# Four edits to the order of instructions inside software-pipelined loops of a graph network kernel

## The chip, the cores and the metric

The kernel runs on one core of one Trainium2 chip. The metric is the device time of one execution in microseconds (us), the median of several runs. A core has TensorE (PE, matrix products), VectorE (DVE), ScalarE (ACT), GpSimd (POOL, here used to issue indirect DMAs) and SyncE (SP, here used to issue all other DMAs). Each works through its own list of instructions in order, and the lists are tied together by semaphores.

## The reference

100000 nodes with 128 features and 50000 edges go through four layers, each followed by a sum with its input and a layer norm:

```
x = _layernorm(x + _L0_gnn_ref(x, src, dst, edge_weight, W, b))                 # 3 hops of a weighted sparse product,
                                                                                # [x, Ax, AAx, AAAx] @ W + b
x = _layernorm(x + _L1_gnn_ref(x, edge_index, edge_attr_48, u, batch0, ...))    # sum, max and mean of edge attributes
                                                                                # per node, then a 2-layer MLP, + x
x = _layernorm(x + _L2_gnn_ref(x, edge_index, Wq, bq, Wk, bk, Wv, bv, ...))     # attention over edges, 2 heads, + skip
x = _layernorm(x + _L3_gnn_ref(x, edge_weight, src, dst))                       # (x + 3 * A x) / 4
```

Most nodes have no edge that ends at them, and for these the whole network is row by row: norm(x W0), MLP, norm, skip product, norm.

## The kernel before

Rows are worked in groups of 512 (four tiles of 128), and each buffer has four slots, so four groups are in flight. 200 groups cover the nodes, 100 groups the edges. After a sorting prologue come these stages:

- **N0**: 12 iterations of 4 slots, 48 groups of nodes alone.
- **EI**: 25 iterations, 100 groups of nodes, and with each one a group of the first hop over the edges.
- **N2**: 13 iterations, 52 groups of nodes, and with each one two half steps of the second hop.
- **s**: 25 iterations, 100 groups of edge sources: third hop, attribute sums, and the same three norms and the MLP for the gathered rows.
- then d (edge targets), attention, and the last layer, whose code the diff doesn't touch.

Each engine's program for a stage is one call of `steps(engine, n, (stage, lag), ...)`. It loops over iterations and slots, and in each turn issues the listed stages in the listed order, each for the group that is `lag` turns old. So the order in the list is the order in the engine's queue, and the lags say which group each stage works on. Nothing else orders the work but semaphores: `ready` waits until a producer has done this group, `reuse` until a buffer's last reader is done, `prior` until the previous group was done (for the eight PSUM banks, which have one slot each).

What one node group goes through, with its engine and the line by which the profile names it:

- SP loads xT (L508), queued behind the stores of older groups' results.
- TensorE `chain_a`: bias (L898) and x W0 (L887; for s also L892) into bank bT1. Semaphore mm1.
- ScalarE `square0` (L1085), VectorE `power0` (sum of squares, ln1vr, L1650), ScalarE `std0` (L1096), VectorE `norm1` (reciprocal L1659, product L1662, writes x1).
- TensorE `chain_b1` turns x1 (L844), ScalarE `x1_out` copies it to SBUF (L1077), TensorE `chain_b2` is the hidden layer (L928), ScalarE `relu` (L1141), TensorE `chain_c` the second layer (bias L898, then L942).
- VectorE `layer2` (L1723) writes t2, ScalarE `square1`, VectorE `power1` (ln2vr), ScalarE `std1`, VectorE `norm2` (L1659, L1662, from t and ln2rs; writes x2).
- TensorE `chain_d1` turns x2 (L844), ScalarE `x2_out`, TensorE `chain_d2` (L980), ScalarE `square2`, VectorE `power2` (ln3vr), ScalarE `std2`, VectorE `norm3` (ln3rs, L1662). SP stores the result.
- A hop adds: POOL gathers rows (L645), VectorE `z_weigh` (L1672), TensorE `z_turn` (L844 from gat), VectorE `z_scan` (L1691), and for the first two hops `z_back` on TensorE and `z_rows` on ScalarE.
- Stage s adds `x_turn` on TensorE (turns the gathered source rows, L844) and `x_src` on ScalarE (copies them to xT, L1077), which chain_a of the same group waits for, and `attr_scan` and `attr_mean` on VectorE (L1762, L1764, L1769).

TensorE's order in one turn of a node stage is b1 (lag 1), a (0), [z_turn (2)], b2 (1), d1 (3), c (2), [z_back], d2 (3). d1 stands ahead of c, so the second layer of one group waits in the queue for the turn of an older group's x2. ScalarE's order is square0, std0, [z_rows], x2_out (3), relu (1), square1 (2), std1 (2), x1_out (0), square2 (3), std2 (3). SP's is load xT (0), store x1 (2), stores of the hop, store of the result (4), load of the row of flags.

Of the kernel before, what the change touches and what calls it, by code (L numbers as in the profile page):

```python
# [40 lines left out]
def gnn_kernel(nc, x_fm, x_rows, src_g, dst_g, dnext_g, src_flat, dst_flat, w_flat, attr_fm,  # L41
# [3 lines left out]
    EI = E_PAD // (SL * G)  # L45
# [8 lines left out]
    N2 = -(-EI // 2)  # L54
    N0 = NI - EI - N2
# [13 lines left out]
    with ctx:  # L69
# [199 lines left out]
        def at(eng, name, s, count):  # L269

            count = count + BASE.get(name, 0)
            if isinstance(count, int) and count <= 0:
                return
            eng.wait_ge(S(name, s), count if by_slot(name) else count * SL + (s + 1 - SL))
            if eng.engine == mybir.EngineType.SP:

                eng.sem_inc(S("go_sp"), 1)
# [36 lines left out]
        def half(stage, e):  # L314

            def one(i, s):
                zi = i * 2 + s // 2
                if not isinstance(i, int) or zi < EI:
                    stage(zi, (2 * s + e) % SL)
            return one  # L320
# [8 lines left out]
        def steps(eng, n, *stages, unrolled=False, peeled=0):  # L329

            def iteration(i):
                for s in range(SL):
                    for stage, lag in stages:
                        back = (s - lag) // SL
                        if not isinstance(i, int) or 0 <= i + back < n:
                            stage(i + back, (s - lag) % SL)

            most = max(lag for _, lag in stages)  # L340
            apart = 2 if most else 1
            for i in range(apart):
                iteration(i)
            if unrolled:
                for i in range(apart, n - peeled):
                    iteration(i)
            elif n - peeled > apart:
                with eng.Fori(apart, n - peeled) as i:
                    iteration(i)
            for i in range(max(apart, n - peeled), n + -(-most // SL)):  # L350
                iteration(i)
# [14 lines left out]
        def seq(k, i):  # L366
            return i + k * EI
# [403 lines left out]
        def _(pe):  # L771
# [75 lines left out]
            def z_turn(k):  # L847

                def stage(i, s):
                    if k == 4:  # L850
                        at(pe, "gathered", s, (seq(4, i) + 1) * 64)
                        prior(pe, "att_src", s, i)
                    else:
                        ready(pe, "weighted", s, seq(min(k, 3), i))
                        prior(pe, "scanned", s, seq(min(k, 3), i))
                    turn(bIN, [gat[s][:, t, 0:P] for t in range(T)]).then_inc(S("turned", s), 1)
                return stage
# [126 lines left out]
            def of(kind, stage, first=0):  # L984
                return lambda i, s: stage(kind, i + first, s)

            def node(first):
# [15 lines left out]
            all_slots(pe, "x2T", NI)  # L1003

            steps(pe, EI, (of("s", chain_b1), 2), (of("s", chain_a), 1), (of("s", chain_b2), 2),
                  (of("s", chain_d1), 4), (z_turn(2), 0), (x_turn, 0), (of("s", chain_c), 3), (of("s", chain_d2), 4))
            all_slots(pe, "x2T", NI + EI)
            all_slots(pe, "x_src", EI)
            all_slots(pe, "scanned", 3 * EI)
# [58 lines left out]
        def _(act):  # L1068
# [10 lines left out]
            def square(kind, k, first=0):  # L1079

                def stage(i, s):
                    c = li(kind, k, i + first)
                    ready(act, ["mm1", "t2", "skip", "fin_sum"][k], s, i if k == 3 else c)
                    at(act, f"variance{k}", (s + 2) % SL, c + s // 2)
                    act.activation(sq[k % 3][s % 2], [bT1, t2[s], bSK, t2[s]][k][:, :, :], ACT.Square  # L1085
                                   ).then_inc(S(f"squared{k}", s), 1)
                return stage

            def std(kind, k, first=0):

                def stage(i, s):
                    c = li(kind, k, i + first)
                    vr, sd, _, _ = lns[k]
                    ready(act, f"variance{k}", s, c)
                    last = kind == "node" and k == 2
                    act.activation(sd[s][:, :], vr[s][:, :], ACT.Sqrt, bias=(eps4c if last else epsc)[:, :],  # L1096
                                   scale=(VAR4 if last else 1.0) / P).then_inc(S(f"deviation{k}", s), 1)
                return stage
# [28 lines left out]
            def x1_out(kind, first=0):  # L1127
                def stage(i, s):
                    c = ci(kind, i + first)
                    ready(act, "x1_turned", s, c)  # L1130
                    reuse(act, "hidden", s, c)
                    evac(x1T[s][:, :], flat(bIN if kind == "d" else bTR), S("x1T", s))
                return stage

            def relu(kind, first=0):
                def stage(i, s):
                    c = ci(kind, i + first)
                    ready(act, "hidden", s, c)
                    reuse(act, "mlp", s, c)
                    for h in range(HC):  # L1140
                        a = act.activation(hT[h][s][:, :], flat(bH[h]), ACT.Relu, bias=b1u[:, h:h + 1])  # L1141
                    a.then_inc(S("relu", s), 1)
                return stage

            def x2_out(kind, first=0):
                def stage(i, s):
                    c = ci(kind, i + first)
                    ready(act, "x2_turned", s, c)
                    reuse(act, "skip", s, c)
                    evac(x2T[s][0:P - 1, :, :], bTR[0:P - 1, :, :], S("x2T", s))  # L1150
                return stage
# [12 lines left out]
            def x_src(i, s):  # L1164
# [1 line left out]
                reuse(act, "mm1", s, ci("s", i))  # L1166
                evac(xT[s][:, :, :], bBK[:, :, :], S("x_src", s))

            steps(act, EI, (square("s", 0), 1), (std("s", 0), 1), (relu("s"), 2), (x2_out("s"), 4), (x_src, 0),
                  (square("s", 1), 3), (std("s", 1), 3), (x1_out("s"), 1), (square("s", 2), 4),  # L1170
                  (std("s", 2), 4))

            steps(act, EI, (x1_out("d"), 0), (square("d", 1), 2), (std("d", 1), 2), (relu("d"), 1))
# [29 lines left out]
        def _(dve):  # L1203
# [440 lines left out]
            def power(kind, k, first=0):  # L1644

                def stage(i, s):
                    c = li(kind, k, i + first)
                    ready(dve, f"squared{k}", s, c)
                    reuse(dve, f"deviation{k}", s, c)
                    dve.tensor_reduce(lns[k][0][s][:, :], sq[k % 3][s % 2][:, :, :], AX.X, ALU.add  # L1650
                                      ).then_inc(S(f"variance{k}", s), 1)
                return stage
# [13 lines left out]
            def z_weigh(k):  # L1666

                def stage(i, s):
                    c = seq(k, i)
                    ready(dve, "gathered", s, seq(5 if k == 3 else k, i), 64)  # L1670
                    g = (i * SL + s) * T
                    dve.tensor_tensor(gat[s][:, :, 0:P], gat[s][:, :, 0:P],  # L1672
                                      pays[:, bass.ds(g, T), 1].bitcast(F32).rearrange("p (t a) -> p t a", a=1
                                                                                       ).to_broadcast([P, T, P]),
                                      ALU.mult).then_inc(S("weighted", s), 1)
                return stage
# [52 lines left out]
            def norm1(kind, first=0):  # L1729
                return norm(kind, 0, lambda s: bT1, x1, "ln1_out", x1_free(kind), first)  # L1730

            def norm2(kind, first=0):
                return norm(kind, 1, lambda s: t2[s], x2, "ln2_out", x2_free(kind), first)

            def node(first):
                return ((norm2("node", first), 3), (power("node", 0, first), 0), (norm1("node", first), 0),
                        (layer2("node", first), 2), (power("node", 1, first), 2), (power("node", 2, first), 3),
                        (norm("node", 2, lambda s: bSK, x4s, "ln4_out", x4_free, first), 3))

            steps(dve, N0, *node(0))  # L1740
            for parity in range(2):
                paid(dve, PB0, parity)
            n2, p0, n1, l2, p1, p2, n3 = node(N0)
            steps(dve, EI, n2, p0, n1, (z_weigh(0), 1), l2, p1, (z_scan(0), 2), p2, n3)
            n2, p0, n1, l2, p1, p2, n3 = node(N0 + EI)
            steps(dve, N2, n2, p0, n1, (half(z_scan(1), 0), 2), (half(z_weigh(1), 0), 1), l2, p1,
                  (half(z_scan(1), 1), 2), (half(z_weigh(1), 1), 1), p2, n3, peeled=1)

            all_slots(dve, "st_x1_", NI * 16)
# [17 lines left out]
            def attr_mean(i, s):  # L1767
# [1 line left out]
                dve.tensor_tensor(atr_e[s][0:AF, :], att_e[s][0:AF, :], fmB[s][0:AF, :], ALU.mult  # L1769
                                  ).then_inc(S("attr_mean", s), 1)  # L1770

            steps(dve, EI, (norm2("s"), 4), (z_weigh(2), 0), (power("s", 0), 1), (norm1("s"), 1), (z_scan(2), 0),
                  (layer2("s"), 3), (power("s", 1), 3), (attr_scan, 0), (power("s", 2), 4), (attr_mean, 0),
                  (norm("s", 2, lambda s: bSK, x3, "ln3_out", x3_free), 4))
            all_slots(dve, "mm1", NI + EI)
# [188 lines left out]
```

## Time and profile before

| | |
|---|---|
| median of 3 runs | 7745.22 us (7743.24 to 7768.82) |
| the profiled execution's own time | 7745.22 us |
| its span, first to last instruction | 7743.2 us |
| busy share of the span | PE 65%, weight loads 45%, DVE 59%, ACT 36%, POOL 62% |
| mean granted clock of TensorE | 0.831 of full speed |
| stage N0, about | 390 to 850 us |
| stage EI, about | 850 to 1800 us |
| stage N2, about | 1800 to 2550 us |
| stage s, about | 2550 to 3760 us |

No engine is busy all the time, so shares alone don't say what sets the time. In the timeline each row gives the start, the length, the engine and line, what is written from what, and in brackets how long the engine stood idle and which instruction released it. Lengths of neighbours overlap a little, so the distance between two starts is what an instruction takes of its queue. PE is matrix products and transposes, PEld the loads of their stationary operand.

### The profile page before, as it was taken

Reading aid. Unit: us, or ns where it says so; the run is one execution under the profiler, and the core shown is the slowest. Engines: PE = TensorE matmul, PEld = TensorE weight load, DVE = VectorE, ACT = ScalarE, POOL = GpSimd, SP = SyncE. Lnnn points to the kernel's source line nnn. Section 1 sums busy time; section 2 is a strip of 40 time slices with the busy share of each in tenths; the row PEclk is TensorE's granted clock in tenths of the full one; section 3 lists DMA queues with packets and bytes.
Section 4 is the critical chain, followed back from the end, with each engine's and each line's share of the span. In section 5 each row is a group of like instructions: output and inputs, shape, how many; then the busy total and the mean of one; then the engine's idle time right before and its main releaser. Section 6 shows DMA issues by size and latency. Waiting matters only on the chain.

```text
span 7743.2 us, 104616 instructions
## 1 busy us (share of the span) xinstructions
PE 5010.9 (65%) x26540; PEld 3473.7 (45%) x26540; DVE 4575.2 (59%) x8424; ACT 2756.6 (36%) x5600; POOL 4815.9 (62%) x4823
## 2 busy tenths in 40 slices
PE   0088788887777799999888988676666611111111
PEld 0055566665666677777544444344444410110110
DVE  8755577776666688888433333777777722222222
ACT  0044455554444344444222222566666600000000
POOL 0054566644554676666577777566666577777777
PEclk9999999998888899999999999777777755555555
DMA  0022466666887898888555555333333332222221
GB/s 15 18 79 85 127 197 194 197 196 171 221 219 208 216 255 253 251 252 251 150 150 152 148 152 144 97 97 96 93 96 93 83 65 65 66 66 64 66 66 56
DMA packets 871313, 1058.31 MB, mean 137 GB/s; under 512 B 144418, under 2 KB 505776, under 8 KB 871078
## 3 DMA queue, kind: packets, MB, share of 16 engines
q1 hardware_dynamic: 717578, 805.42, 33.7%
q0 software_dynamic: 153600, 251.49, 15.1%
q14 instruction: 100, 0.82, 0.0%
q8 instruction: 35, 0.57, 0.0%
HBM read 613.72 MB, written 454.66 MB: 138 GB/s over the span
## 4 chain that ended last, share of the span: by engine, by line
PE 27%; DVE 24%; issue 14%; POOL 14%; ACT 10%; DMA 6%; DVEq 3%; SPq 1%; ACTq 0%; POOLq 0%
PE bank L942 9%; POOL gat L645 6%; PE bank L844 5%; POOL xT L645 4%; DVE x L1662 4%; DMA xT<-in_x_fm 4%; POOL out_rows L658 3%; PE bank L928 3%; ACT x L1115 3%; DVE t L1723 2%; DVE ln3vr L1650 2%; PE bank L931 2%; ACT mbuf L1085 2%; PE bank L1035 2%; PE bank L898 2%
## 5 line engine op out<-in xcount | busy, mean ns | idle before, releaser
L844 PE MATMUL bank<-ident,gat 128*128 128x128 f32 x2400 | 467.6, 328 | 1419.4 <-DVE zT L1691 1318.1
L1085 ACT ACTIVATE mbuf<-t 128x512 f32<-128x512 f32 x500 | 315.3, 631 | 2124.5 <-DVE t L1903 1352.3
L844 PEld LDWEIGHTS bank<-ident,gat 128*128 128x128 f32 x2400 | 332.4, 171 | 1559.8 <-issue 1222.1
L942 PE MATMUL bank<-W2s,hT 128*128 128x128 f32 x6400 | 871.7, 292 | 0.0
L1672 DVE TENSOR_TENSOR gat<-gat,pays 128x512 f32<-128x512 f32 x400 | 272.5, 681 | 973.4 <-DMA gat<-X,pays 954.2
L942 PEld LDWEIGHTS bank<-W2s,hT 128*128 128x128 f32 x6400 | 792.7, 202 | 94.9 <-issue 94.9
L928 PE MATMUL bank<-x1T,W1x 128*128 128x512 f32 x1600 | 802.9, 615 | 23.9 <-ACT x1T L1077 16.6
L671 POOL DMA_INDIRECT pays<-PAY,s_q x400 | 378.2, 945 | 623.6 <-DMA PAY<-payl 338.0
L658 POOL DMA_INDIRECT out_rows<-x,d_out x400 | 453.1, 1133 | 380.1 <-ACT x L1115 283.2
L844 PE MATMUL bank<-ident,x 128*128 128x128 f32 x3200 | 507.4, 282 | 213.3 <-DVE x L1662 207.3
L645 POOL DMA_INDIRECT gat<-in_x_rows,pays x400 | 383.5, 959 | 385.5 <-PE bank L844 281.5
L1141 ACT ACTIVATE hT<-bank,b1u 128x512 f32<-128x512 f32 x800 | 505.7, 686 | 249.9 <-PE bank L931 245.3
L645 POOL DMA_INDIRECT gat<-Z1E,pays x400 | 392.3, 981 | 315.1 <-issue 175.0
L844 PEld LDWEIGHTS bank<-ident,x 128*128 128x128 f32 x3200 | 376.0, 144 | 445.1 <-DVE x L1662 409.0
L645 POOL DMA_INDIRECT gat<-Z2E,pays x400 | 384.0, 960 | 256.7 <-issue 102.0
L728 POOL DMA_INDIRECT VQ<-s_v,s_q x400 | 442.5, 1106 | 121.8 <-issue 121.5
L645 POOL DMA_INDIRECT gat<-X,d_x x400 | 401.2, 1003 | 184.3 <-issue 131.9
L1691 DVE TENSOR_TENSOR_SCAN zT<-fB,zT,bank 128x512 f32<-128x512 f32 x400 | 508.3, 1271 | 1.4 <-PE bank L844 1.4
L645 POOL DMA_INDIRECT x<-in_x_rows,s_src x400 | 426.4, 1066 | 121.9 <-issue 121.9
L898 PE MATMUL bank<-bias,ones 3*128 3x512 bf16 x800 | 316.9, 396 | 281.6 <-DMA xT<-in_x_fm 196.3
L645 POOL DMA_INDIRECT gat<-X,s_src x400 | 385.1, 963 | 160.3 <-issue 160.0
L658 POOL DMA_INDIRECT out_rows<-x,s_out x400 | 400.4, 1001 | 123.5 <-issue 114.7
(342 smaller groups left out, 11938.1 us busy)
## 6 DMA issues: line engine op xcount, KB each, us to landing
X<-x SPq DMA_DIRECT2D x700, 256.0 KB, 3.7
fB<-row_s_same SPq DMA_DIRECT2D x400, 256.0 KB, 5.3
xT<-in_x_fm SPq DMA_DIRECT2D x200, 256.0 KB, 4.7
out_rows<-x SPq DMA_DIRECT2D x200, 256.0 KB
ffB<-rows_last_notlast SPq DMA_DIRECT2D x100, 512.0 KB
Z1T<-zT SPq DMA_DIRECT2D x100, 256.0 KB, 2.1
Z1E<-zE SPq DMA_DIRECT2D x100, 256.0 KB
Z2T<-zT SPq DMA_DIRECT2D x100, 256.0 KB, 8.3
```

Source lines behind the costliest of these rows:

```text
L645: pool.indirect_dma_start(out=tile[:, t, 0:width], out_offset=None, in_=table, in_offset=bass.IndirectOffsetOnAxis(ap=index[t], axis=0)).t ...
L658: pool.indirect_dma_start(out=table, out_offset=bass.IndirectOffsetOnAxis(ap=index[t], axis=0), in_=rows[t], in_offset=None, bounds_check= ...
L671: pool.indirect_dma_start(out=pays[:, c, :], out_offset=None, in_=PAY, in_offset=bass.IndirectOffsetOnAxis(ap=s_q[:, c:c + 1], axis=0)).th ...
L728: pool.indirect_dma_start(out=VQ, out_offset=bass.IndirectOffsetOnAxis(ap=index, axis=0), in_=rows, in_offset=None, bounds_check=E_PAD - 1 ...
L844: mm = pe.transpose(dst[:, t, :], tiles[t], ident[:, :])
L898: pe.matmul(bank_[:, :, :], ones3[:, :], bias3[:, k:k + 1, :].to_broadcast([3, T, P]), start=True, stop=False, skip_group_check=True)
L928: mm = pe.matmul(bH[h][:, :, :], W1x[:, cols], x1T[s][:, :], start=True, stop=kind != "d")
L942: mm = pe.matmul(bMLP[:, t, :], hT[h][s][:, t * P:(t + 1) * P], W2s[:, h, :], start=False, stop=h == HC - 1, skip_group_check=True)
L1085: act.activation(sq[k % 3][s % 2], [bT1, t2[s], bSK, t2[s]][k][:, :, :], ACT.Square).then_inc(S(f"squared{k}", s), 1)
L1141: a = act.activation(hT[h][s][:, :], flat(bH[h]), ACT.Relu, bias=b1u[:, h:h + 1])
L1662: dve.tensor_tensor(dst[s], src(s)[:, :, :], rs[s][:, :].rearrange("p (t a) -> p t a", a=1).to_broadcast([P, T, P]), ALU.mult).then_inc(S( ...
L1691: dve.tensor_tensor_scan(zT[s][:, :], fB[s][:, :], flat(bIN), zT[s - 1][:, G - 1:G], ALU.mult, ALU.add).then_inc(S("scanned", s), 1)
```

## The change

In four lists the order of the stages changes; no lag, no instruction and no buffer does. In all node stages VectorE issues power0 ahead of norm2 instead of behind it. In stage s VectorE issues z_weigh and power0 ahead of norm2, TensorE issues x_turn behind the second layer (chain_c) instead of ahead of it, and ScalarE issues x_src behind square1 and std1 instead of ahead of them.

```
# TensorE, stage s
 steps(pe, EI, (of("s", chain_b1), 2), (of("s", chain_a), 1), (of("s", chain_b2), 2),
-      (of("s", chain_d1), 4), (z_turn(2), 0), (x_turn, 0), (of("s", chain_c), 3), (of("s", chain_d2), 4))
+      (of("s", chain_d1), 4), (z_turn(2), 0), (of("s", chain_c), 3), (x_turn, 0), (of("s", chain_d2), 4))
# ScalarE, stage s
-steps(act, EI, (square("s", 0), 1), (std("s", 0), 1), (relu("s"), 2), (x2_out("s"), 4), (x_src, 0),
-      (square("s", 1), 3), (std("s", 1), 3), (x1_out("s"), 1), (square("s", 2), 4),
+steps(act, EI, (square("s", 0), 1), (std("s", 0), 1), (relu("s"), 2), (x2_out("s"), 4),
+      (square("s", 1), 3), (std("s", 1), 3), (x_src, 0), (x1_out("s"), 1), (square("s", 2), 4),
       (std("s", 2), 4))
# VectorE, all node stages
 def node(first):
-    return ((norm2("node", first), 3), (power("node", 0, first), 0), (norm1("node", first), 0),
+    return ((power("node", 0, first), 0), (norm2("node", first), 3), (norm1("node", first), 0),
             (layer2("node", first), 2), (power("node", 1, first), 2), (power("node", 2, first), 3),
             (norm("node", 2, lambda s: bSK, x4s, "ln4_out", x4_free, first), 3))
-n2, p0, n1, l2, p1, p2, n3 = node(N0)
-steps(dve, EI, n2, p0, n1, (z_weigh(0), 1), l2, p1, (z_scan(0), 2), p2, n3)
-n2, p0, n1, l2, p1, p2, n3 = node(N0 + EI)
-steps(dve, N2, n2, p0, n1, (half(z_scan(1), 0), 2), (half(z_weigh(1), 0), 1), l2, p1,
+p0, n2, n1, l2, p1, p2, n3 = node(N0)
+steps(dve, EI, p0, n2, n1, (z_weigh(0), 1), l2, p1, (z_scan(0), 2), p2, n3)
+p0, n2, n1, l2, p1, p2, n3 = node(N0 + EI)
+steps(dve, N2, p0, n2, n1, (half(z_scan(1), 0), 2), (half(z_weigh(1), 0), 1), l2, p1,
       (half(z_scan(1), 1), 2), (half(z_weigh(1), 1), 1), p2, n3, peeled=1)
# VectorE, stage s
-steps(dve, EI, (norm2("s"), 4), (z_weigh(2), 0), (power("s", 0), 1), (norm1("s"), 1), (z_scan(2), 0),
+steps(dve, EI, (z_weigh(2), 0), (power("s", 0), 1), (norm2("s"), 4), (norm1("s"), 1), (z_scan(2), 0),
       (layer2("s"), 3), (power("s", 1), 3), (attr_scan, 0), (power("s", 2), 4), (attr_mean, 0),
       (norm("s", 2, lambda s: bSK, x3, "ln3_out", x3_free), 4))
```

## Rows read from the trace of the kernel before

**Rows 1.** Timeline of stage EI: start us, length us, engine, line, operation, wait before it.

```profile
1520.28 0.69 DVE L1662 TENSOR_TENSOR x<-t,ln2rs 128x512 f32<-128x512 f32 x1
...
1528.73 0.69 DVE L1662 TENSOR_TENSOR x<-bank,ln3rs 128x512 f32<-128x512 f32 x1
...
1529.34 0.17 DVE L1659 RECIPROCAL ln2rs<-ln2sd 128x4 f32<-128x4 f32 x1
...
1529.58 0.69 DVE L1662 TENSOR_TENSOR x<-t,ln2rs 128x512 f32<-128x512 f32 x1
...
1530.19 0.68 DVE L1650 TENSOR_REDUCE ln1vr<-mbuf 128x4 f32<-128x512 f32 x1
...
1530.33 0.66 PE L844 MATMUL bank<-ident,x 128*128 128x128 f32 x4 [0.56 <-DVE x L1662]
```

**Rows 2.** Matmuls of L942, stage EI: us, PE busy (x), PEld busy (x), PEclk, ...

```profile
1000.00:1800.00 800.00, 174.39 (x1360) 158.21 (x1360) 1.00 0.64 194
```

**Rows 3.** Waits of TensorE: N0, then EI (two), then N2: us, times, longest.

```profile
PE bank L844 <- DVE x L1662: 63.7, 45, 1.6
...
PE bank L898 <- DMA xT<-in_x_fm: 68.5, 86, 7.0
PE bank L844 <- DVE x L1662: 37.2, 75, 3.0
...
PE bank L898 <- DMA xT<-in_x_fm: 111.5, 25, 9.5
```

**Rows 4.** Waits of VectorE in stage EI, 900 to 1750 us.

```profile
DVE t L1723 <- PE bank L942: 47.4, 91, 2.5
...
DVE ln1rs L1659 <- ACT ln1sd L1096: 32.8, 90, 0.4
```

**Rows 5.** The chain that ended last, a piece in stage N2.

```profile
2117.34 6.46 DMA xT<-in_x_fm
```

**Rows 6.** Stage s: us, busy (x) of PE, PEld, DVE, ACT, POOL, PEclk, DMA, GB/s.

```profile
2580.00:3690.00 1110.00, 1051.47 (x7368) 835.84 (x7367) 937.33 (x1413) 482.95 (x1037) 779.29 (x770) 1.00 0.89 252
```

**Rows 7.** Timeline of stage s, TensorE, ScalarE and VectorE.

```profile
3004.86 0.69 DVE L1662 TENSOR_TENSOR x<-t,ln2rs 128x512 f32<-128x512 f32 x1
...
3006.21 0.66 PE L844 MATMUL bank<-ident,gat 128*128 128x128 f32 x4
...
3006.70 0.60 PE L844 MATMUL bank<-ident,x 128*128 128x128 f32 x4
...
3008.59 0.60 ACT L1077 COPY xT<-bank 128x512 f32<-128x512 f32 x1
...
3010.86 0.38 PE L898 MATMUL bank<-bias,ones 3*128 3x512 bf16 x1
...
3011.95 0.56 ACT L1077 COPY x1T<-bank 128x512 f32<-128x512 f32 x1
...
3014.63 0.39 PE L892 MATMUL bank<-W0I,zT 128*128 128x128 f32 x2
...
3014.85 1.88 PE L928 MATMUL bank<-x1T,W1x 128*128 128x512 f32 x4
...
3016.59 0.75 DVE L1662 TENSOR_TENSOR x<-t,ln2rs 128x512 f32<-128x512 f32 x1 [0.16 <-issue]
...
3017.40 0.33 PE L844 MATMUL bank<-ident,x 128*128 128x128 f32 x1 [0.67 <-DVE x L1662]
```

**Rows 8.** Timeline of stage N0, ScalarE's square0 and VectorE's norm3.

```profile
615.19 0.58 ACT L1085 ACTIVATE mbuf<-bank 128x512 f32<-128x512 f32 x1
...
615.65 0.69 DVE L1662 TENSOR_TENSOR x<-bank,ln3rs 128x512 f32<-128x512 f32 x1 [0.16 <-issue]
```

**Rows 9.** Timeline of stage N2, a group whose load is late.

```profile
2123.92 0.69 DVE L1662 TENSOR_TENSOR x<-t,ln2rs 128x512 f32<-128x512 f32 x1
...
2126.70 0.69 DVE L1650 TENSOR_REDUCE ln1vr<-mbuf 128x4 f32<-128x512 f32 x1 [2.08 <-ACT mbuf L1085]
...
2129.05 0.14 PEld L844 LDWEIGHTS bank<-ident,x 128*128 128x128 f32 x1 [0.24 <-issue]
```

## The prediction

> **What bounds the kernel now.** I read the chain that ended last first, then the timeline of one group in each of the four stages that the diff touches, then the waits of TensorE and VectorE in the same stretches. The stages are N0 (48 groups, nodes alone), EI (100 groups, nodes with one hop), N2 (52 groups, nodes with two half hops each) and s (100 groups, source rows). The later stages keep their code.
>
> The reader should see a loop that closes once per group. In EI TensorE starts turning x2 only when norm2 is done, then runs the second layer in its queue; layer2, square1, power1, the scan, power2, std2 and norm3 follow, and norm2 of the next group is queued right behind norm3. From norm2 at 1520.28 to norm2 at 1529.58 are 9.30 us, and the first turn of x2 starts at 1530.33, 0.06 us behind norm2's end, after 0.56 us of waiting for it [rows 1]. Over 800 us of this stage 1360 second-layer matmuls, 16 to a group, make 85 groups, 9.41 us each [rows 2]; the 0.11 above 9.30 is groups that wait for the load of xT instead. TensorE waited for norm2 45 times in N0 and 75 times in EI [rows 3]. VectorE isn't full: it waits for the second layer's matmuls in 91 groups of EI, 0.52 us each, and for ScalarE's std0 0.36 us in each group [rows 4].
>
> N2 is another matter. There TensorE never stood waiting for norm2; it waited 111.5 us for xT, every second group [rows 3]. Norm3 lets the stores on the SP queue go, the load of xT is queued behind them and takes 6.46 us [rows 5], and TensorE goes on when it lands.
>
> In s TensorE is busy 1051 of 1110 us, but it too stood idle for 0.67 us behind norm2 [rows 6, 7]. Norm2 to norm2 are 11.73 us, start to start [rows 7].
>
> **The change part by part.** Nothing is added or removed; four things change their place in a queue.
>
> (1) Power0 ahead of norm2 in the node stages. Norm3, the instruction before, starts at 1528.73, and norm2's reciprocal follows 0.61 us later. Power0 now takes that place. One such instruction costs 0.61 us of the queue, not its 0.68: the next one starts 0.61 us after it (norm2 at 1529.58, power0 at 1530.19; in the same way the reciprocal behind norm3) [rows 1]. So norm2 ends 0.61 us later after the same norm3. Everything behind it on the loop (turn of x2, second layer, layer2, square1, power1, scan, power2, norm3) shifts with it. Does power0 wait there itself? It needs square0, which in N0 ends at 615.19 + 0.58 = 615.77, while the earliest place for power0 is 615.65 + 0.61 = 616.26 [rows 8]. It doesn't wait.
> What is gained: norm2 now fills the 0.36 us that VectorE waited for std0 [rows 4]. But what that wait delays (norm1 and the hop's weighing) isn't on the loop, and VectorE already waits 0.52 us later in the same group for the second layer. That gain costs and gives nothing.
> N0: 0.61 x 45 groups that waited for norm2 = 28 us. Bounds 0.55 and 0.70 a group, 25 and 32.
> EI: the loop becomes 9.30 + 0.61 = 9.91. The path by the load of xT doesn't contain norm2; it now has more slack, and the groups it used to lengthen are covered. So 9.91 - 9.41 = 0.50 x 100 = 50 us. Bounds: only the 75 groups with a wait, 46; all 100 in full, 61.
>
> (2) The same in N2. In the group whose xT is late, power0 waits until 2126.70 for square0, and norm2, which used to be done at 2123.92 + 0.69, will queue behind it: 2126.70 + 0.61 for power0, 0.24 for the reciprocal (1529.34 to 1529.58), 0.69: ends at 2128.24. TensorE reaches the turn of x2 at 2129.05 [rows 1, 9], so 0.8 us of cover is left. In the other group the cover is thin, but it isn't the one the chain runs through. Taken at 0. Bounds: no gain, since the chain goes by norm3, SP and the load, none of which moves; if the cover is gone in one group of two, 26 x 0.61 = 16 us.
>
> (3) s, VectorE: norm2 goes behind both z_weigh and power0, 2 x 0.61 = 1.22 us. On TensorE x_turn leaves the place between the turn of x2 and the second layer, where it takes 3006.70 - 3006.21 = 0.49 us [rows 7]. By these two alone the loop gets 1.22 - 0.49 = 0.73 us longer.
>
> (4) s, ScalarE: x_src goes behind square1 and std1. Its result xT is what chain_a of TensorE multiplies in the next iteration. Before, it was there at 3008.59 + 0.60, and chain_a started at 3010.86. Now it can't start before the place that x1_out had, 3011.95, because std1 waits for power1; the second layer is 0.49 earlier, so 3011.46, done 3012.06, and chain_a starts at about 3012.10 instead of 3010.86: 1.24 us late. (I take 0.04 us for each handing over from engine to engine; the one in [rows 1] is 0.06, and by that the three here would add 0.06 in all.) What is late next: chain_a's last matmul ends at 3014.63 + 0.39 + 1.24 = 3016.26, square0 0.04 + 0.60 later at 3016.90, and power0, which now stands in front of norm2, can't start before 3016.94. Then 0.61 + 0.24 + 0.69: norm2 ends at 3018.48. Before, it ended at 3016.59 + 0.70 = 3017.29 (its 0.75 is an odd one). That is 1.19, say 1.18 us per group, more than the 0.73 of (3), so it takes its place and isn't added [rows 7]. The other user, the hidden layer, ends at 3014.85 + 1.88 + 1.24 = 3017.97, before norm2's end, so it hides. Moving x_src and power0 together makes the loop; either alone would leave slack.
> s: 1.18 x 100 = 118 us. Bounds: 73 if x_src is in time after all; 130 with twice the 0.06 for handing over.
>
> Sum: 28 + 50 + 0 + 118 = 196 us. The profiled execution took 7745.2 us (span 7743.2 and 2.0 around it), which is also the median of the three runs. 7745 + 196 = 7941.
>
> **The rivals.**
> (A) Only the queue positions count in s, and x_src is in time: 28 + 50 + 73 = 151, 7896. For it: the two paths in s differ by only 0.45 us in my working. Against: std1 can't be earlier than power1, and that follows the second layer.
> (B) TensorE's work sets stage s. It is busy 95% of it [rows 6], its work is unchanged, so s would stay and the total be 28 + 50 = 78, 7823. Against: it is idle 0.67 us behind norm2 in that iteration [rows 7], and the ends of matmuls are modelled, so 95% busy isn't yet a full engine. The Trainium skill (Perfetto Trace Analysis, Identifying the Most-Contended Engine) says that matmul busy time is a poor measure of how full TensorE is, and weight-load busy time the better one; the trace has 836 us of weight loads in the same 1110 us, 75% [rows 6], which speaks for 7941 against 7823.
> (C) Faster: VectorE's own queue is the bound, and filling its wait for std0 pays. 0.36 x 300 groups = 108 us, and 49 us for x_turn out of the way: 7588. It decides as soon as VectorE has no wait for the second layer. It has one of 0.52 us in 91 groups [rows 4], and TensorE waits for norm2, which the change makes later, so this needs the loop to be read wrongly.
> (D) No change within 0.3%: loads bound EI as they do N2. TensorE waited 68.5 us for xT in EI [rows 3], but those waits lie inside the loop, ahead of a further wait for norm2.
> (E) Worse: in N2 a late norm2 and a late load fall together and the SP queue's stores slip behind it, 16 us or more, and s at its upper bound: 28 + 61 + 16 + 130 = 235, 7980.
>
> **How the numbers follow.** Forecast 0.72, (A) 0.13, (B) 0.03, (C) 0.03, (D) 0.03, (E) 0.06. A measurement of this kernel can tell about 0.3% (23 us) from no change. Faster has (C), same (D), slower all others: 0.03, 0.03, 0.94. The range takes in (A) and (E) with some 20 us beyond (A) and a little beyond (E), for groups that change between load-bound and loop-bound: 7872 to 7985. (B), (C) and (D) stay out.
>
> **What would show it.** In EI and N0, start of norm3 to start of norm2 grows from 0.85 to 1.46 us, and norm2 to norm2 from 9.30 to about 9.91, with TensorE still waiting for norm2. TensorE's waits for xT in EI shrink. N2 keeps its length. In s the iteration is about 12.9 us, TensorE's bias matmul of chain_a waits for ScalarE's copy of xT, and power0 waits for square0 just before norm2; with (A) it is 12.5 and neither waits. VectorE's waits for std0 are gone everywhere. The forecast fails if TensorE doesn't wait for norm2 after the change, if N2's alternation of loads falls into another rhythm (it is a matter of when SP gets to each load), or if longer waits in s drop TensorE's clock, which was granted in full there [rows 6].

## The result and the profile after

The changed kernel took 7963.5 us, median of 4 runs (7950.96 to 7977.72), against 7744.23 us before (7734.70 to 7768.82, 4 runs). The ratio is 1.0279, interval 1.0248 to 1.0309: slower by 219 us by the medians. The forecast was 7941, 196 us slower, and the range was 7872 to 7985.

The profiled execution after has a span of 7971.2 us, 228.0 more than the one of before. Where they lie can be read by four events that both traces have: the first weighing of a gathered row on VectorE (N0's work is then nearly done), the last store of hop 1's rows and of hop 2's rows on SP, and the first layer2 of stage d.

| stage | before, us | after, us | difference | forecast |
|---|---|---|---|---|
| start to first z_weigh (N0) | 876.8 | 916.4 | 39.6 | 28 |
| to the last store of hop 1 (EI) | 953.3 | 1010.8 | 57.5 | 50 |
| to the last store of hop 2 (N2) | 689.1 | 692.8 | 3.7 | 0 |
| to the first layer2 of stage d (s) | 1258.2 | 1379.7 | 121.5 | 118 |
| the rest | 3965.8 | 3971.5 | 5.7 | 0 |

The timeline of stage EI after, one group, VectorE and TensorE:

```profile
1798.21 0.69 DVE L1662 TENSOR_TENSOR x<-bank,ln3rs 128x512 f32<-128x512 f32 x1
1798.81 0.68 DVE L1650 TENSOR_REDUCE ln1vr<-mbuf 128x4 f32<-128x512 f32 x1
1799.41 0.17 DVE L1659 RECIPROCAL ln2rs<-ln2sd 128x4 f32<-128x4 f32 x1
...
1799.65 0.69 DVE L1662 TENSOR_TENSOR x<-t,ln2rs 128x512 f32<-128x512 f32 x1
1800.26 0.17 DVE L1659 RECIPROCAL ln1rs<-ln1sd 128x4 f32<-128x4 f32 x1
...
1800.39 0.66 PE L844 MATMUL bank<-ident,x 128*128 128x128 f32 x4 [1.01 <-DVE x L1662]
...
1809.54 0.69 DVE L1662 TENSOR_TENSOR x<-t,ln2rs 128x512 f32<-128x512 f32 x1
```

Power0 stands at 1798.81, 0.60 us behind norm3, and norm2 follows 1.44 us behind norm3, where it was 0.85 [rows 1]. The reciprocal of norm1 no longer waits for std0. TensorE waits 1.01 us for norm2, where it was 0.56. Norm2 to norm2 are 9.89 us instead of 9.30.

The matmuls of the second layer in the same 800 us of EI (columns as in [rows 2]), and the waits of TensorE in EI, 980 to 1860 us, and in s, 2700 to 3900 us (us in total, times, longest):

```profile
1000.00:1800.00 800.00, 164.19 (x1280) 148.93 (x1280) 1.00 0.61 184
```

```profile
PE bank L844 <- DVE x L1662: 106.5, 88, 1.3
PE bank L898 <- DMA xT<-in_x_fm: 17.7, 56, 0.7
...
PE bank L898 <- ACT xT L1077: 120.5, 90, 1.5
PE bank L844 <- DVE x L1662: 55.7, 92, 0.8
```

1280 matmuls are 80 groups, 10.00 us each, where it was 9.41 [rows 2]. TensorE's waits for norm2 in EI grew to 106.5 us, and those for xT shrank to 17.7. The 37.2 and 68.5 of [rows 3] take in the start of the stage, with one wait of 7.0 us; from 930 to 1790 us the kernel before has 32.3 us for norm2 and 58.3 for xT. The load has more time, since the loop is longer. In s there is a wait that wasn't there before, for ScalarE's copy of xT. The loop of s after:

```profile
3227.55 0.69 DVE L1662 TENSOR_TENSOR x<-t,ln2rs 128x512 f32<-128x512 f32 x1
...
3234.12 0.56 ACT L1077 COPY xT<-bank 128x512 f32<-128x512 f32 x1
...
3234.74 0.38 PE L898 MATMUL bank<-bias,ones 3*128 3x512 bf16 x1 [1.29 <-ACT xT L1077]
...
3238.93 0.60 ACT L1085 ACTIVATE mbuf<-bank 128x512 f32<-128x512 f32 x1 [1.51 <-PE bank L892]
3239.56 0.69 DVE L1650 TENSOR_REDUCE ln1vr<-mbuf 128x4 f32<-128x512 f32 x1 [0.43 <-ACT mbuf L1085]
...
3240.41 0.69 DVE L1662 TENSOR_TENSOR x<-t,ln2rs 128x512 f32<-128x512 f32 x1
```

Copy of xT, chain_a, square0, power0, norm2: each waits for the one ahead. Norm2 to norm2 are 12.86 us here; over four groups they are 13.20, 13.04, 12.86 and 12.77, mean 12.97. The forecast said about 12.9 and named this chain.

N0 shows something that the forecast's sum didn't have. Three groups of four there take 9.89 us from norm2 to norm2 and the fourth 10.25 (before: 9.30 and 9.65), but 7 of 41 take 11.4 to 12.3. The timeline of one of these, and then the granted clock (the column after PEld) by stretches:

```profile
664.36 0.69 DVE L1662 TENSOR_TENSOR x<-t,ln2rs 128x512 f32<-128x512 f32 x1
665.10 0.57 PEld L844 LDWEIGHTS bank<-ident,x 128*128 128x128 f32 x4 [2.74 <-DVE x L1662]
...
666.54 3.07 PE L942 MATMUL bank<-W2s,hT 128*128 128x128 f32 x16
```

```profile
662.00:664.00 2.00, 1.19 (x3) 0.19 (x1) 1.56 (x4) 0.89 (x2) 1.39 (x3) 1.00 0.03 1
664.00:666.00 2.00, 0.90 (x4) 0.57 (x4) 1.71 (x5) 0.30 (x1) 1.56 (x2) 0.82 0.58 142
666.00:668.00 2.00, 2.00 (x9) 1.56 (x9) 0.05 (x1) 1.75 (x3) 0.94 (x1) 0.50 0.78 254
```

After a wait for norm2, during which no stationary operand was loaded for 2.74 us, the clock is granted at 0.50, TensorE's lower level of 1.2 GHz, and the sixteen matmuls of the second layer take 3.07 us. In the neighbouring groups they take 2.05. Yet TensorE's waits for norm2 are alike in the long groups and the short ones, 1.9 to 2.2 us. And the kernel before has two such groups in the same stretch, with waits of 1.3 to 1.6 us.

### The profile page after: what moved, and what is told of

The parts are those of the page before. It is cut to its first block, busy times and chain, and to the rows that moved or that the text cites. A ratio compares the mean times of both kernels' runs of the same rounds, so it can differ in the third digit from the quotient of the medians.

```text
span 7971.2 us, 104639 instructions
## 1 busy us (share of the span) xinstructions
PE 5009.4 (63%) x26540; PEld 3480.2 (44%) x26540; DVE 4569.7 (57%) x8424; ACT 2796.5 (35%) x5600; POOL 4880.6 (61%) x4823
## 4 chain that ended last, share of the span: by engine, by line
PE 31%; DVE 20%; POOL 14%; issue 13%; ACT 11%; DMA 5%; DVEq 4%; SPq 1%; ACTq 0%; POOLq 0%
PE bank L942 10%; POOL gat L645 6%; PE bank L844 4%; POOL xT L645 4%; POOL out_rows L658 3%; PE bank L892 3%; ACT mbuf L1085 3%; ACT x L1115 3%; PE bank L928 3%; DMA xT<-in_x_fm 3%; DVE x L1662 3%; DVE t L1723 2%; PE bank L1035 2%; PE bank L898 2%; PE bank L931 2%
## 5 line engine op out<-in xcount | busy, mean ns | idle before, releaser
L942 PE MATMUL bank<-W2s,hT 128*128 128x128 f32 x6400 | 881.9, 295 | 0.0
L942 PEld LDWEIGHTS bank<-W2s,hT 128*128 128x128 f32 x6400 | 802.8, 204 | 96.0 <-issue 96.0
L645 POOL DMA_INDIRECT gat<-Z2E,pays x400 | 453.3, 1133 | 318.1 <-PE bank L844 163.2
```

The source lines that it names most:

```text
L645: pool.indirect_dma_start(out=tile[:, t, 0:width], out_offset=None, in_=table, in_offset=bass.IndirectOffsetOnAxis(ap=index[t], axis=0)).t ...
L942: mm = pe.matmul(bMLP[:, t, :], hT[h][s][:, t * P:(t + 1) * P], W2s[:, h, :], start=False, stop=h == HC - 1, skip_group_check=True)
```

## The experiments

Differences in us below are ratio minus 1 times the median before of the same chip session (7758 to 7768 us); stage lengths are from the one profiled execution of each kernel by the events of the table above.

**Half of the change each.** First the node stages alone: the lists of stage s are those of before, the rest is as changed.

```
-    return ((norm2("node", first), 3), (power("node", 0, first), 0), (norm1("node", first), 0),
+    return ((power("node", 0, first), 0), (norm2("node", first), 3), (norm1("node", first), 0),
...
-steps(dve, EI, n2, p0, n1, (z_weigh(0), 1), l2, p1, (z_scan(0), 2), p2, n3)
+steps(dve, EI, p0, n2, n1, (z_weigh(0), 1), l2, p1, (z_scan(0), 2), p2, n3)
...
```

> Only the node stages are changed (power0 ahead of norm2 in N0, EI and N2); stage s is that of before. Loop theory (norm2 to turn of x2 to second layer to norm3 to norm2 sets N0 and EI, the load of xT sets N2): N0 +40 and EI +57 as in the trace of after, N2 within 5 of before, in all 101 us more, about 7845. Rival (the node edits cost little and stage s carries nearly all): under 30 us more.

1.0126, interval 1.0098 to 1.0154: 98 us more. EI took 1011.3 us as in the changed kernel, N2 706.5. N0 ended at 922.9 us, 6.5 later than in the changed kernel with the same lists: 12 of its 41 groups were long.

Then stage s alone, all three lists as changed, the node stages as before.

```
-      (of("s", chain_d1), 4), (z_turn(2), 0), (x_turn, 0), (of("s", chain_c), 3), (of("s", chain_d2), 4))
+      (of("s", chain_d1), 4), (z_turn(2), 0), (of("s", chain_c), 3), (x_turn, 0), (of("s", chain_d2), 4))
...
-steps(dve, EI, (norm2("s"), 4), (z_weigh(2), 0), (power("s", 0), 1), (norm1("s"), 1), (z_scan(2), 0),
+steps(dve, EI, (z_weigh(2), 0), (power("s", 0), 1), (norm2("s"), 4), (norm1("s"), 1), (z_scan(2), 0),
...
```

> Only stage s is changed (all three of its lists). Loop theory: 100 groups at 12.9 instead of 11.74 us, about 122 us more, 7866, and with the kernel of the node edits alone it adds up to the 219 of the whole change. Rival (stages lean on each other through loads and stores in flight): the two don't add up, by 20 us or more.

1.0152, interval 1.0126 to 1.0179: 118 us more, stage s 1378.6 us. The two halves sum to 0.0278, the whole is 0.0279. By the intervals the sum is known to about 0.004 (30 us); within that, the stages don't lean on each other.

**Stage s in its parts.** VectorE's list alone:

```
-steps(dve, EI, (norm2("s"), 4), (z_weigh(2), 0), (power("s", 0), 1), (norm1("s"), 1), (z_scan(2), 0),
+steps(dve, EI, (z_weigh(2), 0), (power("s", 0), 1), (norm2("s"), 4), (norm1("s"), 1), (z_scan(2), 0),
```

> Only VectorE's list of stage s is changed: norm2 behind z_weigh and power0; x_turn and x_src stay. Loop theory: norm2 is 2 x 0.61 us later in the loop and the turn of x_turn stays in it: 11.74 + 1.22 = 12.96 us a group, 122 us more, as much as all three edits of s together. ScalarE's copy x_src isn't waited for. Rival (the parts simply add, with x_src as the main cost): 73 us or less.

1.0131, interval 1.0105 to 1.0156: 102 us more, stage s 1363.5 us, 105 more than before. So VectorE's list alone gives nearly all that the three edits of s give together. The missing 0.17 us a group is in this piece of its chain:

```profile
3218.28 0.70 DVE x L1662
3218.98 0.04 issue
3219.02 1.53 PE bank L844 x12
3220.55 0.32 PE bank L898
```

The three turns take 1.53 us here. In the same chain of the kernel before they take 1.70, since z_turn had to wait for z_weigh; z_weigh now comes ahead of norm2:

```profile
3005.61 1.70 PE bank L844 x12
```

TensorE's and ScalarE's lists, with VectorE's as before:

```
-      (of("s", chain_d1), 4), (z_turn(2), 0), (x_turn, 0), (of("s", chain_c), 3), (of("s", chain_d2), 4))
+      (of("s", chain_d1), 4), (z_turn(2), 0), (of("s", chain_c), 3), (x_turn, 0), (of("s", chain_d2), 4))
...
-steps(act, EI, (square("s", 0), 1), (std("s", 0), 1), (relu("s"), 2), (x2_out("s"), 4), (x_src, 0),
-      (square("s", 1), 3), (std("s", 1), 3), (x1_out("s"), 1), (square("s", 2), 4),
+steps(act, EI, (square("s", 0), 1), (std("s", 0), 1), (relu("s"), 2), (x2_out("s"), 4),
+      (square("s", 1), 3), (std("s", 1), 3), (x_src, 0), (x1_out("s"), 1), (square("s", 2), 4),
```

> Only TensorE's and ScalarE's lists of stage s are changed: x_turn behind the second layer and x_src behind std1; VectorE as before. What the prediction said (either alone leaves slack): norm2's loop gets 0.49 us shorter, 11.25, and nothing else binds: 0 to 49 us less. Theory formed since: x_src late makes a loop of TensorE itself, x_src, chain_a, hidden layer, turn of x2, second layer, layer2, square1, power1, std1, x_src, of 12.4 us: 0.67 x 100 = 67 us more, with TensorE waiting for the copy of xT and no longer for norm2.

1.0051, interval 1.0025 to 1.0077: 40 us more, stage s 1296.2 us. The sign is that of the theory formed since, the size is 0.38 us a group instead of 0.67. Its waits, 2700 to 3700 us, show that norm2 isn't waited for any more:

```profile
PE bank L898 <- ACT xT L1077: 111.2, 83, 1.5
```

Its chain shows in part why the loop is shorter than I worked out: it counts 1.72 us for the hidden layer and 0.87 for the two turns behind it, where I had added 1.88 and 1.21. Neighbouring matmuls overlap. That would be 0.50 us less, and 0.29 was missing, so other pieces must be longer than I took them; they weren't followed up.

ScalarE's list alone:

```
-steps(act, EI, (square("s", 0), 1), (std("s", 0), 1), (relu("s"), 2), (x2_out("s"), 4), (x_src, 0),
-      (square("s", 1), 3), (std("s", 1), 3), (x1_out("s"), 1), (square("s", 2), 4),
+steps(act, EI, (square("s", 0), 1), (std("s", 0), 1), (relu("s"), 2), (x2_out("s"), 4),
+      (square("s", 1), 3), (std("s", 1), 3), (x_src, 0), (x1_out("s"), 1), (square("s", 2), 4),
```

> Only ScalarE's list of stage s is changed: x_src behind std1; x_turn stays ahead of the second layer. Theory of TensorE's own loop: 12.4 + 0.49 for the turn that stays in it = 12.9 us a group, 116 us more. If chain_a's wait is covered by TensorE's wait for norm2: at most 20 us more.

1.0248, interval 1.0225 to 1.0271: 193 us more, stage s 1446.8 us, far more than any theory gave. The wait for the copy is there as expected. The rest I put down to the clock, from this trace alone; no run filled this wait. Columns as in [rows 6], 2700 to 3900 us, and then two matmul rows behind such a wait:

```profile
2700.00:3900.00 1200.00, 1043.87 (x6842) 880.36 (x6843) 880.17 (x1319) 464.39 (x967) 703.09 (x689) 0.92 0.78 216
```

```profile
3207.66 0.37 PE L898 MATMUL bank<-bias,ones 3*128 3x512 bf16 x1 [1.82 <-ACT xT L1077]
3207.96 0.64 PE L887 MATMUL bank<-W0I,xT 128*128 128x128 f32 x2
...
3208.39 1.06 PE L892 MATMUL bank<-W0I,zin 128*128 128x128 f32 x4
```

Four such matmuls take 0.61 us at the full clock. Of 88 groups 29 are 12.4 to 12.7 us long, somewhat less than the 12.9 expected, and 59 are 14.1 to 14.3. If all were of the short kind, mean 12.58, the stage would be longer than before by 0.85 x 100 = 85 us; by that estimate some 104 of the 189 us are in the long groups. The waits are 1.6 to 1.9 us in both kinds. The changed kernel waits 1.2 to 1.5 us at this place and was granted the full clock, 1.00, over the same 1200 us.

TensorE's list alone:

```
-      (of("s", chain_d1), 4), (z_turn(2), 0), (x_turn, 0), (of("s", chain_c), 3), (of("s", chain_d2), 4))
+      (of("s", chain_d1), 4), (z_turn(2), 0), (of("s", chain_c), 3), (x_turn, 0), (of("s", chain_d2), 4))
```

> Only TensorE's list of stage s is changed: x_turn behind the second layer; x_src stays ahead of square1. Loop theory: 0.49 us leaves the loop, but square1 now has to wait until x_src has copied what is turned only after the second layer, 0.38 us later than it could start: 0.11 us a group less, 11 us less in all. If the queue of ScalarE doesn't bind: 49 us less.

0.9962, interval 0.9950 to 0.9974: 30 us less, stage s 1236.6 us, 22 less than before, between the two expectations.

This kernel's profiled execution shows something else. Its N0 has the lists of before, and nearly the same waits for norm2, mostly 1.3 to 1.6 us, and yet 13 of its 41 groups there are 10.1 to 10.9 us long, where the kernel before had two. N0, 390 to 830 us (the kernel before has a clock of 0.99 there, the changed one 0.97):

```profile
390.00:830.00 440.00, 367.63 (x2066) 264.57 (x2067) 230.06 (x444) 209.22 (x448) 221.60 (x235) 0.95 0.29 81
```

So how often the clock falls in N0 differs between executions in which N0's lists are the same and TensorE's waits nearly so; what decides it was left open. N0 ended at 875.3 to 887.9 us in the eight kernels with its lists of before.

**x_turn into the wait.** The turn of the source rows goes ahead of the turn of x2:

```
-      (of("s", chain_d1), 4), (z_turn(2), 0), (x_turn, 0), (of("s", chain_c), 3), (of("s", chain_d2), 4))
+      (x_turn, 0), (of("s", chain_d1), 4), (z_turn(2), 0), (of("s", chain_c), 3), (of("s", chain_d2), 4))
```

> Stage s, TensorE: x_turn goes ahead of the turn of x2 (d1) instead of behind it, into the 0.5 to 0.7 us in which TensorE waits for norm2; all else as before. Loop theory: 0.49 us leaves the loop and takes no other place on it: 11.25 us a group, 49 us less, 7695. Rival (TensorE's work, 95% busy, sets stage s): no change.

0.9949, interval 0.9933 to 0.9965: 40 us less. Norm2 to norm2 are 11.21 to 11.36 us. TensorE did the same work in less time, so its work wasn't what set stage s. But little was left: its wait for norm2, 2700 to 3600 us, is nearly used up, and it is busy 887 of the 900 us, with the weight loads at 710, 79%:

```profile
PE bank L844 <- DVE x L1662: 11.6, 60, 0.2
```

```profile
2700.00:3600.00 900.00, 886.70 (x6214) 709.84 (x6213) 783.81 (x1197) 406.92 (x875) 699.63 (x655) 1.00 0.94 262
```

**The long groups of N0.** The changed kernel, with matmuls into a bank that N0 doesn't read, in TensorE's wait:

```
+    def fill(i, s):
+        for k in range(12):
+            pe.matmul(bIN[:, k % T, :], W1x[:, 0:P], W2s[:, 0, :], start=True, stop=True)
+
-    steps(pe, N0, *node(0))
+    b1, a, b2, d1, c, d2 = node(0)
+    steps(pe, N0, b1, a, b2, (fill, 0), d1, c, d2)
```

> The changed kernel with 12 matmuls more per group in stage N0, into a bank that nobody reads there, between the hidden layer and the turn of x2, where TensorE stands idle for 2.0 us. The result of the program is the same. Clock theory (in N0 the longer wait for norm2 lets TensorE's clock drop every few groups, and the second layer then takes 3.07 instead of 2.05 us: groups of 11.4 us among groups of 9.9): the 11.4 us groups go, N0 is about 10 us shorter than in the changed kernel, although TensorE does more. Rival (the long groups have another cause, a queue or a load): N0 as long as or longer than in the changed kernel.

1.0282, interval 1.0264 to 1.0300, no different from the changed kernel. The clock was 1.00 all through N0, but the filling took 2.7 us a group, more than the wait, and TensorE itself then set 10.36 us a group. So once more with half (the filling is written here by its name):

```
-    steps(pe, N0, *node(0))
+    steps(pe, N0, *node(0)[:3], (fill, 0), *node(0)[3:])        # fill with range(6)
```

> The changed kernel with 6 matmuls (12 passes of 0.11 us, 1.3 us) more per group in stage N0 instead of 12, between the hidden layer and the turn of x2. The result of the program is the same. With 12 the clock stayed at full speed, but their 2.7 us are longer than the 2.0 us of idle time and pushed the turn of x2 back themselves: 10.36 us a group. Clock theory: 6 fit into the idle time, every group takes 9.9 us, none 11.4, N0 about 10 to 20 us shorter than in the changed kernel. Rival (the long groups have another cause): N0 as in the changed kernel.

The whole kernel: 1.0271, interval 1.0257 to 1.0285, which can't tell it from 1.0279. The stage of the one profiled execution differs: N0 ended at 901.9 us against 916.4 in the changed kernel, 14.5 us earlier with more work in it. Its 41 groups take 9.9 to 10.3 us, none 11.4. With either filling no group of N0 was long. N0, 390 to 830 us:

```profile
390.00:830.00 440.00, 397.26 (x2540) 302.88 (x2540) 219.52 (x433) 207.72 (x436) 216.90 (x227) 1.00 0.28 78
```

**Norm2 off the loop.** From the kernel before, norm2 of the node stages ahead of norm3, one turn earlier:

```
-    return ((norm2("node", first), 3), (power("node", 0, first), 0), (norm1("node", first), 0),
+    return ((power("node", 0, first), 0), (norm1("node", first), 0),
             (layer2("node", first), 2), (power("node", 1, first), 2), (power("node", 2, first), 3),
-            (norm("node", 2, lambda s: bSK, x4s, "ln4_out", x4_free, first), 3))
+            (norm2("node", first), 2), (norm("node", 2, lambda s: bSK, x4s, "ln4_out", x4_free, first), 3))
...
-steps(dve, EI, n2, p0, n1, (z_weigh(0), 1), l2, p1, (z_scan(0), 2), p2, n3)
+steps(dve, EI, p0, n1, (z_weigh(0), 1), l2, p1, (z_scan(0), 2), p2, n2, n3)
...
```

> The kernel before with norm2 of the node stages taken out of its place behind norm3 and put ahead of norm3, with lag 2 instead of 3: directly behind power2, where VectorE waits for std2. Then norm2 is done a good microsecond before TensorE needs it, and it is no longer on the loop. Loop theory: N0 goes from 9.4 to about 8.4 us a group (the queue of VectorE or the copy of x1 then binds), EI from 9.41 to 9.05 at best, where the loop by the load of xT binds; N2 unchanged; 50 to 90 us less. Rival (loads bind EI, and N0 only moves the wait): within 20 us of before.

0.9979, interval 0.9968 to 0.9990: 16 us less. N0 ended at 814.7 us, 62 earlier than before, with 8.0 to 8.5 us a group. But EI took 988.6 us, 35 more than before. Its waits, 960 to 1780 us, and then a group of it:

```profile
PE bank L898 <- DMA xT<-in_x_fm: 82.2, 54, 2.2
```

```profile
1315.89 0.37 PE L898 MATMUL bank<-bias,ones 3*128 3x512 bf16 x1 [2.04 <-DMA xT<-in_x_fm]
1316.19 1.87 PE L887 MATMUL bank<-W0I,xT 128*128 128x128 f32 x8
```

TensorE now waits for the load, in fewer places and longer, and behind the wait of 2.04 us its eight matmuls take 1.87 us instead of 1.16. The granted clock of EI was 0.94 from 1000 to 1700 us. About a third of its groups take 11.1 to 12.3 us and the others 8.4 to 10.2, mostly less than the 9.30 of before. How much of the 35 us is the late loads and how much the clock wasn't separated.

The same in stage s, and nothing else:

```
-steps(dve, EI, (norm2("s"), 4), (z_weigh(2), 0), (power("s", 0), 1), (norm1("s"), 1), (z_scan(2), 0),
-      (layer2("s"), 3), (power("s", 1), 3), (attr_scan, 0), (power("s", 2), 4), (attr_mean, 0),
+steps(dve, EI, (z_weigh(2), 0), (power("s", 0), 1), (norm1("s"), 1), (z_scan(2), 0),
+      (layer2("s"), 3), (power("s", 1), 3), (attr_scan, 0), (power("s", 2), 4), (norm2("s"), 3), (attr_mean, 0),
```

> The kernel before with norm2 of stage s put behind power2 with lag 3 instead of 4; x_turn and x_src stay. Loop theory: norm2 leaves the loop, TensorE no longer waits for it, and TensorE's own work of 11.1 to 11.2 us a group sets the stage: 50 to 60 us less. Rival (VectorE's longer path to norm3, skip product and std2 binds): no change.

1.0004, interval 0.9993 to 1.0015: no change. A new wait took the place of the old one. Its waits, 2700 to 3600 us, and then a piece of a group:

```profile
PE bank L844 <- DVE gat L1672: 60.1, 77, 0.9
```

```profile
3219.70 0.17 DVE L1659 RECIPROCAL ln2rs<-ln2sd 128x4 f32<-128x4 f32 x1
...
3220.63 0.68 DVE L1769 TENSOR_TENSOR zin<-zE,ffB 48x512 f32<-48x512 f32 x1
...
3222.11 0.69 DVE L1672 TENSOR_TENSOR gat<-gat,pays 128x512 f32<-128x512 f32 x1
...
3222.85 0.66 PE L844 MATMUL bank<-ident,gat 128*128 128x128 f32 x4 [0.80 <-DVE gat L1672]
```

z_weigh still follows norm3 on VectorE, z_turn follows z_weigh, and the second layer is queued behind z_turn. And norm2 is still on that loop: it takes VectorE's queue from 3219.70 to 3220.63, ahead of attr_mean, norm3 and z_weigh instead of behind norm3. In EI VectorE waited 0.36 us a group for std2 at this place; in s it has no such wait, so norm2 finds no gap to go into. That is the rival named in the expectation, VectorE's path to norm3.

Both of these, with x_turn ahead of the turn of x2:

> Both together (norm2 early in the node stages and in s) and x_turn ahead of the turn of x2. Loop theory: the gains of the two kernels with norm2 early add, 100 to 150 us less; x_turn's place brings nothing more, since TensorE's work then sets s wherever the turn stands. Rival: the gains of x_turn's place (35 us in its own run) come on top.

0.9944, interval 0.9929 to 0.9960: 43 us less, 7710.3 us, the fastest kernel here beside the one with x_turn alone moved into the wait (their intervals overlap). N0 61 less, s 38 less, and EI 50 more. The edits that helped were N0's norm2 and s's x_turn; the two of them alone, with EI as before, weren't run.

**N2.** Eight kernels had N2's list of before: 689.1 to 716.3 us, mean 704.6. Four had the changed one: 692.8 to 719.8, mean 707.6. What the change costs there is below what N2 varies by itself, and the profiled execution of before was the lowest of all. How the loads meet the stores there was left open.

## Why the prediction was right, and where it was off

**The loop through norm2** was right in its mechanism. The waits, the distance from norm3 to norm2 (1.44 us, forecast 1.46) and the 9.89 us (9.91) are as the forecast said, and the kernel that takes norm2 off the loop in N0 gains 62 us there.

**EI, the term 0.50 x 100 = 50.** It measured 57.5. The step that failed is where the 0.11 between 9.30 and 9.41 was put down to groups that wait for xT, and so taken to vanish. After the change it is 10.00 against 9.89, still 0.11. It belongs to both kernels; in the timeline before, every fourth group of N0 and of EI takes 9.65 us instead of 9.30, once per turn of the loop over the four slots, which is 0.09 of it; the rest are a few longer groups. The term should have been the full 0.59, 59 us. This was its upper bound.

**N0, the term 28.** It measured 39.6 and lay above the bound of 32. The step that failed took only the queue's 0.61 us and put the clock at nothing (and 0.61 x 45 is 27.45, not 28). Group by group the queue's part is right, 9.30 to 9.89 and 9.65 to 10.25. Of the 39.6 us, 14.5 went away when TensorE was kept busy during its wait, with the clock at 1.00, and 25.1 remained, about what the queue gives. That the long groups come of the clock is well supported, since none is left with either filling. That the longer wait brought them isn't shown: the nodes-only kernel, with the same N0, measured 46.1 with 12 long groups, and the kernel with x_turn behind the second layer had 13 with the N0 of before. The prediction named a falling clock as what would break it, in s; it fell in N0. The Trainium skill (TensorE: Matmul & The Clock Gate, HAM oscillation — how this bites in real kernels) describes waits between bursts of matmuls after which the next burst runs at the lower clock; the trace agrees, with 3.07 against 2.05 us, but here it happens in some groups only, where the case described there has it each time.

**N2, taken at 0.** 3.7 us in the two profiled executions, within what the stage varies. The 0.8 us of cover wasn't tested by itself.

**s, the term 118.** 121.5, and the chain is the one that was named. But one sentence on it was wrong: that x_src and power0 make the loop together and that either alone would leave slack. Norm2 behind z_weigh and power0 alone costs 105 us in the stage; x_turn and x_src alone cost 38, through a loop of TensorE with ScalarE that the prediction hadn't looked for; x_src alone costs 189, with the clock down. I read these as different loops through one group, of which the longest counts. For VectorE's part alone I would have said 122, and the 0.17 us that z_turn no longer waits for z_weigh was missing in the working. It was missing in the 0.73 of rival (A) as well. The 0.49 us for x_turn was misread: 3006.21 to 3006.70 is z_turn's time in the queue, and x_turn's own is 3006.70 to 3007.23, 0.53.

**Rival (B)**, TensorE's work sets s, is refuted twice: s grew by 121.5 us with the same work, and it shrank by 35 us when one turn was moved into the wait. But the 75% of the weight loads, which the prediction took as the better measure of how full TensorE is, isn't borne out: with the turn in the wait TensorE waits only 11.6 of 900 us while its weight loads show 79%. The 95% was near the truth, and (B) failed because norm2's loop was a little longer still, 11.73 us against 11.3. **Rival (C)**: VectorE's waits for std0 are gone, as expected, and nothing was gained by it. **(D)**: the waits for xT went down, not up; TensorE waited longer for loads in EI only when norm2 was taken off the loop, and there the clock fell as well.

## What to carry to other kernels

In engines with in-order queues that work on several groups at once, look for the loop that closes once per group, and price a reordered instruction by the distance between starts times the groups, if it is on that loop. Look then for the next loop: cutting one gives only the difference to the next longest, moving an instruction to another place on the same loop gave nothing in stage s, and delaying something off the loop may make a new one that is longer. Work that is needed anyway and stands on the loop can be moved into a wait, as x_turn was, for 35 us of stage s. A wait of TensorE can cost more than itself by the clock at which the matmuls behind it run, and since its falls differ between executions with the same N0, the profile of one execution doesn't price it.

## What the runs showed of the hardware

A wait of TensorE can cost more than its length, when the clock falls behind it. In stage s waits of 1.2 to 1.5 us for xT left the granted clock at 1.00. With 1.6 to 1.9 us (x_src moved alone) it was 0.92 over the stage, and two groups of three took 14.1 to 14.3 instead of 12.4 to 12.7 us. The length of the wait doesn't settle it: these waits are alike in the long and the short groups, and in N0, with waits of 1.3 to 1.6 us, the clock was 0.99 in the kernel before and 0.95 in another kernel with the same N0. With six more matmuls of TensorE per group in N0, which left waits of 0.6 to 0.8 us, the clock was 1.00 and the stage 14.5 us shorter than in the changed kernel, in one profiled execution of each.
